# Attention in steps of four heads, with values in four column groups and softmax sums over pairs of key tiles

### Which function is being tuned?

```python
qkv = x @ w_qkv.T + b_qkv                      # x: (2, 2048, 1024); 32 query heads, 8 key/value heads of 32
q = apply_rope(q, 0); k = apply_rope(k, 0)
k = jnp.repeat(k, 4, axis=1); v = jnp.repeat(v, 4, axis=1)
scores = jnp.einsum('bhqd,bhkd->bhqk', q, k) / math.sqrt(32)
scores = jnp.where(causal[None, None, :, :], scores, jnp.float32(-1e+20))
attn = jax.nn.softmax(scores, axis=-1)
out = jnp.einsum('bhqk,bhkd->bhqd', attn, v)
x = _layernorm(x + (out @ w_o.T + b_o))
x = _layernorm(x + _L0_ffn_ref(x, up, down, perm))
```

### What was edited?

A step takes the four query heads that share a key/value head, so there are 16 groups of 40 steps. The columns of ones leave the value tiles: values are 32 columns wide and the four heads stand in four column groups of 32. The sums come from matmuls with a tile of ones over `pairs`, the sum of the probabilities of two successive key tiles, which POOL computes; they are issued every second step, at least three steps behind the scores. The exponentials of a step are two instructions of two heads, and `probs` has five slots of four heads. The sums take a PSUM bank of their own (`ps_l`), and `MB`, the banks for maxima, goes from 3 to 2. The units of maxima are now all placed between the four score matmuls, ahead of values and sums. `LEAD`, the steps by which the maxima run ahead, goes from 17 to 20, now counted in steps of four heads. Queries are loaded chunk by chunk, and sums are copied and stored apart from the outputs.

```diff
-SLOTS = 2
-NPAIR = B * H // 2
+NQ = B * KV
+GRP = H // KV
-RING = 4
-OB, MB = 1, 3
+RING = 5
+MB = 2
-LEAD = 17
+LEAD = 20
 LAG = 2
+SUM_LAG = 4
...
-BETWEEN = {0: (0, 0, 0, 0), 1: (0, 0, 0, 1), 2: (0, 1, 0, 1), 3: (1, 1, 0, 1), 4: (1, 1, 1, 1)}
...
+        pairs = sb("pairs", [P, 2, GRP, CH], F32)
...
         ps_s = ctx.enter_context(nc.psum_tensor("ps_s", [P, 2, 2, CH], F32))
-        ps_o = ctx.enter_context(nc.psum_tensor("ps_o", [P, OB, CH], F32))
+        ps_o = ctx.enter_context(nc.psum_tensor("ps_o", [P, CH], F32))
+        ps_l = ctx.enter_context(nc.psum_tensor("ps_l", [P, CH], F32))
         ps_m = ctx.enter_context(nc.psum_tensor("ps_m", [P, MB, CH], F32))
...
+                    act.wait_ge(added, 2 * ((x - RING) // 2 + 1))
+                for i in range(2):
+                    act.wait_ge(s_ready, 2 * x + i + 1)
+                    act.activation(probs[:, x % RING, 2 * i:2 * i + 2, off:CH], ps_s[:, i, :, off:CH], ACT.Exp,
+                                    scale=HD ** -0.5).then_inc(exp_done, 1)
...
+            def mask(x):
+                off = place(x)[3]
+                pool.wait_ge(exp_done, 2 * x + 2)
+                diagonal = probs[:, x % RING, :, off:off + P]
+                pool.affine_select(out=diagonal, in_=diagonal, compare_op=ALU.is_ge, fill=0.0, base=0,
+                                   pattern=[[0, GRP], [1, P]], channel_multiplier=-1).then_inc(masked, 1)
+
+            def add_pair(x):
+                _, c, kt, off = place(x)
+                first = place(x - 1)[3]
+                pool.wait_ge(exp_done, 2 * x + 2)
+                if kt * P >= c * CH:
+                    pool.wait_ge(masked, diagonals_to(x))
+                if x >= 5:
+                    pool.wait_ge(summed, x // 2 - 1)
+                if first < off:
+                    pool.tensor_copy(pairs[:, x // 2 % 2, :, first:off], probs[:, (x - 1) % RING, :, first:off])
+                for i in range(2):
+                    heads = slice(2 * i, 2 * i + 2)
+                    pool.tensor_tensor(pairs[:, x // 2 % 2, heads, off:CH], probs[:, (x - 1) % RING, heads, off:CH],
+                                       probs[:, x % RING, heads, off:CH], ALU.add).then_inc(added, 1)
+
+            for x in range(TOTAL):
+                _, c, kt, _ = place(x)
+                if kt * P >= c * CH:
+                    mask(x)
+                if x % 2 == 1:
+                    add_pair(x)
...
+            def values(x):
+                p, c, kt, off = place(x)
+                if kt == 0 and x:
+                    pe.wait_ge(o_copied, p * CPB + c)
+                pe.wait_ge(exp_done, 2 * x + 2)
+                if kt * P >= c * CH:
+                    pe.wait_ge(masked, diagonals_to(x))
+                for j in range(GRP):
+                    ins = pe.matmul(ps_o[j * HD:(j + 1) * HD, off:CH], v_st[:, p % 2, kt, :], probs[:, x % RING, j, off:CH],
+                                    start=(kt == 0), stop=ends_chunk(x), skip_group_check=True)
+                ins.then_inc(pv_done, 1)
+
+            def pair_sums(x):
+                p, c, kt, _ = place(x)
+                off = place(x - 1)[3]
+                if kt == 1 and x > 1:
+                    pe.wait_ge(l_copied, p * CPB + c)
+                pe.wait_ge(added, 2 * (x // 2 + 1))
+                for j in range(GRP):
+                    ins = pe.matmul(ps_l[j * HD:(j + 1) * HD, off:CH], ones[:, :], pairs[:, x // 2 % 2, j, off:CH],
+                                    start=(kt == 1), stop=ends_chunk(x), skip_group_check=True)
+                ins.then_inc(summed, 1)
...
+            for x in range(TOTAL + SUM_LAG):
+                p, ns = units_at(x) if x < TOTAL else (0, range(0))
+                done = 0
+                for j in range(GRP if x < TOTAL else 0):
+                    scores(x, j)
+                    upto = -(-len(ns) * (j + 1) // GRP)
+                    for n in ns[done:upto]:
+                        unit(p, n)
+                    done = upto
+                if 0 <= x - LAG < TOTAL:
+                    values(x - LAG)
+                if x - SUM_LAG + 1 > 0 and (x - SUM_LAG + 1) % 2 == 1:
+                    pair_sums(x - SUM_LAG + 1)
```

More of the change, by code:

```diff
@@ L303, in units_of_maxima @@
     for c in range(CPB):
-        mine = [(j, t, g) for t in range(c * TPC, (c + 1) * TPC) for g in range(c + 1) for j in range(2)]
+        mine = [(j, t, g) for t in range(c * TPC, (c + 1) * TPC) for g in range(c + 1) for j in range(GRP)]
         if c:
@@ L313, with units_before, units_at, step_of_rows @@
 assert NUNIT % MB == 0
-def units_before(step):
+def units_before(place):
     width = [CH - max(kt * P - c * CH, 0) for c, kt in STEPS]
     width = width[LEAD:] + width[:LEAD]
-    return NUNIT if step == NSTEP else (NUNIT - 1) * sum(width[:step]) // sum(width[:-1])
+    return NUNIT if place == NSTEP else (NUNIT - 1) * sum(width[:place]) // sum(width[:-1])
 EARLY = units_before(NSTEP - LEAD)
[L328 to L332, removed]
-BETWEEN = {0: (0, 0, 0, 0), 1: (0, 0, 0, 1), 2: (0, 1, 0, 1), 3: (1, 1, 0, 1), 4: (1, 1, 1, 1)}
-EARLY_ROWS = [c for c in range(CPB) if UNITS.index(("rows", c)) < EARLY]
+def units_at(x):
+    p, step = divmod(x, NSTEP)
+    if step < LEAD:
+        return p, range(units_before(NSTEP - LEAD + step), units_before(NSTEP - LEAD + step + 1))
+    if p + 1 < NQ:
+        return p + 1, range(units_before(step - LEAD), units_before(step - LEAD + 1))
+    return p, range(0)
+def step_of_rows(p, c):
+    n = UNITS.index(("rows", c))
+    return next((x for x in range(max(p - 1, 0) * NSTEP, TOTAL) if units_at(x)[0] == p and n in units_at(x)[1]), -1)
+def place(x):
+    p, step = divmod(x, NSTEP)
+    c, kt = STEPS[step]
+    return p, c, kt, max(kt * P - c * CH, 0)
+def ends_chunk(x):
+    return 0 <= x < TOTAL and x % NSTEP + 1 in CHUNK_END
 def attend(nc, qk_halves, v_keys, identity, w_o, perm, wo_hi, wo_lo, att_o, att_l, att_inv):
@@ L347, in sem @@
             return ctx.enter_context(nc.semaphore(name))
[L350 to L353, removed]
+        q_st = sb("q_st", [P, CPB, GRP, CH], F32R)
+        k_st = sb("k_st", [P, 2, S], F32R)
+        v_st = sb("v_st", [P, 2, QT, HD], F32)
+        probs = sb("probs", [P, RING, GRP, CH], F32)
+        pairs = sb("pairs", [P, 2, GRP, CH], F32)
         o_sb = sb("o_sb", [P, 2, CH], F32)
+        l_sb = sb("l_sb", [P, 2, CH], F32)
+        ones = sb("ones", [P, HD], F32)
         ident = sb("ident", [P, P], F32)
@@ L371, in attend @@
         ident_in = sem("ident_in")
-        loaded = [sem(f"loaded{i}") for i in range(SLOTS)]
+        q_loaded = [sem(f"q_loaded{c}") for c in range(CPB)]
+        kv_loaded = [sem(f"kv_loaded{i}") for i in range(2)]
         s_ready = sem("s_ready")
@@ L376, in attend @@
         pv_done = sem("pv_done")
+        added = sem("added")
+        summed = sem("summed")
         o_copied = sem("o_copied")
+        l_copied = sem("l_copied")
         o_stored = [sem(f"o_stored{i}") for i in range(2)]
+        l_stored = [sem(f"l_stored{i}") for i in range(2)]
         m_ready = sem("m_ready")
@@ L383, in attend @@
         dve_passed = sem("dve_passed")
-        pool_passed = sem("pool_passed")
         block = ctx.enter_context(nc.Block())
@@ L396, in attend, with diagonals_to @@
         NDIAG = CPB * TPC
[L397 to L407, removed]
+        Q_LOADS, KV_LOADS, ROW_LOADS = 2, 3, 2
+        def diagonals_to(x):
+            p, step = divmod(x, NSTEP)
+            return p * NDIAG + sum(kt * P >= c * CH for c, kt in STEPS[:step + 1])
@@ L409, in _ @@
         @block.sync
         def _(sp):
[L411 to L424, removed]
@@ L426, in load_rows, with load_q, load_kv @@
-            def load_rows(p, s, c):
+            def load_q(p, c):
+                b, g = divmod(p, KV)
+                heads = qk_halves[b, g * GRP:(g + 1) * GRP, :, :, c * CH:(c + 1) * CH]
+                sp.dma_start(q_st[0:HD, c, :, :].bitcast(F32), heads[:, 0:2].rearrange("h v i t -> (v i) h t")).then_inc(q_loaded[c], DMA)
+                sp.dma_start(q_st[HD:ROWS, c, :, :].bitcast(F32), heads.rearrange("h v i t -> (v i) h t")).then_inc(q_loaded[c], DMA)
+            def load_kv(p):
+                b, g = divmod(p, KV)
+                head = qk_halves[b, g + H].rearrange("v i t -> (v i) t")
+                sp.dma_start(k_st[0:2 * HD, p % 2, :].bitcast(F32), head).then_inc(kv_loaded[p % 2], DMA)
+                sp.dma_start(k_st[2 * HD:ROWS, p % 2, :].bitcast(F32), head[0:HD, :]).then_inc(kv_loaded[p % 2], DMA)
+                sp.dma_start(v_st[:, p % 2, :, :], v_keys[b, g]).then_inc(kv_loaded[p % 2], DMA)
@@ L428, in load_rows @@
+            def load_rows(p, c):
                 sp.wait_ge(m_used, p * NUNIT + UNITS.index(("rows", c)) + 1 + MB)
                 for half in range(2):
[L430 to L444, removed]
+                    first = half * GRP * TPC
@@ new lines, in load_rows, with store_o @@
```

(194 more changed lines are left out.)

23 lines of the change are left out of this document (13 added, 10 removed).

### What did one profiled run look like?

The page is one execution under the profiler, slowest core; times in us unless marked ns, Lnnn a source line. Parts: engine busy times, 40 slices in busy tenths (PEclk is TensorE's granted clock), DMA queues, the critical chain, the costliest instruction groups (busy, mean ns, idle before and its releaser), DMA issues. The chain is left out here.

```text
span 4016.8 us, 45949 instructions
## 1 busy us (share of the span) xinstructions
PE 3699.2 (92%) x15900; PEld 2052.9 (51%) x15900; DVE 2258.4 (56%) x4782; ACT 1596.5 (40%) x1812; POOL 913.1 (23%) x1010
## 2 busy tenths in 40 slices
PE   6989986999999999999999999999999688886996
PEld 5777774444444444444444444444444466663442
DVE  3222224666666666666666666666665277663544
ACT  2011011544444444444454454444455122224553
POOL 2334332000100000000000000000000355551676
PEclk9999996999999999999999999999999899898998
DMA  4333343211111121121121121121120445538562
GB/s 143 110 121 105 108 123 116 54 41 34 48 48 34 43 53 34 37 59 34 34 62 34 34 62 34 34 62 34 33 66 11 130 159 186 201 127 197 133 164 84
DMA packets 234213, 323.68 MB, mean 81 GB/s; under 512 B 116480, under 2 KB 125056, under 8 KB 224640
## 3 DMA queue, kind: packets, MB, share of 16 engines
q1 hardware_dynamic: 222336, 283.00, 25.6%
q0 software_dynamic: 11648, 37.76, 2.9%
HBM read 205.35 MB, written 114.29 MB: 80 GB/s over the span
## 5 line engine op out<-in xcount | busy, mean ns | idle before, releaser
L504 ACT ACTIVATE probs<-ps_s 128x1024 f32<-128x1024 f32 (+3 forms) x1280 | 1132.8, 896 | 1066.4 <-PE ps_s L637 1063.9
L555 DVE TENSOR_REDUCE part_max<-ps_m 128x1 f32<-128x512 f32 x1536 | 1006.6, 686 | 384.9 <-PE ps_m L609 370.1
L651 PE MATMUL ps_o<-probs,v_st 128*64 128x512 f32 (+3 forms) x5120 | 1210.9, 553 | 0.9
L609 PE MATMUL ps_m<-k_st,q_st 96*128 96x512 f32 (+3 forms) x2560 | 1041.1, 412 | 37.8 <-DMA v_st<-v_keys 36.0
L609 PEld LDWEIGHTS ps_m<-k_st,q_st 96*128 96x128 f32 x2560 | 485.9, 190 | 841.0 <-DVE part_max L555 451.3
L637 PE MATMUL ps_s<-q_st,k_st 98*128 98x512 f32 (+3 forms) x2560 | 821.8, 375 | 1.7 <-DVE wo_lo L582 1.7
L522 POOL TENSOR_SCALAR_AFFINE_SELECT probs<-probs 128x256 f32<-128x256 f32 x512 | 208.4, 407 | 2240.8 <-ACT probs L504 2240.8
L551 DVE CUSTOM_DVE_ANT_0 scratch<-ps_m,causal 128x128 f32<-128x128 f32 (+3 forms) x1024 | 490.3, 488 | 356.3 <-PE ps_m L609 342.7
L637 PEld LDWEIGHTS ps_s<-q_st,k_st 98*128 98x128 f32 x2560 | 468.8, 190 | 108.7 <-issue 55.5
L651 PEld LDWEIGHTS ps_o<-probs,v_st 128*64 128x64 f32 x5120 | 256.9, 135 | 345.0 <-issue 319.1
L262 PE MATMUL ps_qk<-x_hi,w_hi 128*128 128x512 f32 x640 | 258.3, 404 | 84.1 <-DVE prod L235 59.7
(11 more groups left out here) (87 smaller groups left out, 3128.8 us busy)
## 6 DMA issues: line engine op xcount, KB each, us to landing
qk_halves<-halves SPq DMA_DIRECT2D x160, 256.0 KB
q_st<-qk_halves SPq DMA_DIRECT2D x64, 512.0 KB, 7.8
x_in<-x_chunks SPq DMA_DIRECT2D x9, 2048.0 KB, 10.0
k_st<-qk_halves SPq DMA_DIRECT2D x32, 512.0 KB, 4.8
q_st<-qk_halves SPq DMA_DIRECT2D x64, 256.0 KB, 7.2
att_o<-o_sb SPq DMA_DIRECT2D x256, 64.0 KB
x_hi<-x_high SPq DMA_DIRECT2D x32, 512.0 KB, 4.9
x_lo<-z SPq DMA_DIRECT2D x32, 512.0 KB, 4.1
```

Of the source, the lines that this page charges most:

```text
L504: act.activation(probs[:, n % RING, :, off:CH], ps_s[:, n % 2, :, off:CH], ACT.Exp, scale=HD ** -0.5).then_inc(exp_done, 1)
L555: dve.tensor_reduce(part_max[:, j, t, g:g + 1], ps_m[:, n % MB, 0:w], AX.X, ALU.max).then_inc(m_used, 1)
L609: pe.matmul(ps_m[:, n % MB, 0:w], q_st[0:ROWS, s, j, t * P:(t + 1) * P], k_st[0:ROWS, s, g * CH:g * CH + w], start=True, stop=True).then_i ...
L651: ins = pe.matmul(ps_o[2 * HD * j:2 * HD * (j + 1), c % OB, off:CH], v_st[:, s, kt, :], probs[:, n % RING, j, off:CH], start=(kt == 0), st ...
```

### What were the times without the change?

| what | value |
|---|---|
| time, median of 3 runs | 4020.4 us (4017.38 to 4023.23) |
| the profiled execution's own time | 4018.6 us |
| span of the profiled execution | 4016.8 us |
| PE busy, share of span | 3699.2 us, 92% |
| DVE / ACT / POOL busy | 2258.4 / 1596.5 / 913.1 us |
| L651, values: busy, count | 1210.9 us, 5120 |
| L609, units of maxima: busy, count | 1041.1 us, 2560 |
| L637, scores: busy, count | 821.8 us, 2560 |
| from 1500 to 2000 us: PE / DVE / ACT / POOL busy | 498.73 / 325.59 / 245.76 / 42.33 us |
| granted TensorE clock, 800 to 3100 us | 1.00 of full speed |

### Did it help?

New time over old: 1.0145, so slower.

| | before | after |
|---|---|---|
| time, median of 4 runs each | 4020.61 us (4017.38 to 4023.23) | 4081.02 us (4069.6 to 4083.22) |
| span of the profiled execution | 4016.8 us | 4080.8 us |
| first unit of maxima starts | 668.8 us | 667.6 us |
| first exponential of a step starts | 709.5 us | 742.1 us |
| last copy of attend ends | 3129.8 us | 3190.8 us |

The kernel became slower: ratio 1.0145, 95% interval 1.0124 to 1.0165. The two profiled executions lose 61 us up to the end of attend, and 3 us more behind it. Of the 61 us, 33 are gone before the first step and 28 in the steps, which is 1.8 us for each of 16 groups (153.0 against 151.3).

What follows compares the result with a forecast made beforehand. Attention was taken as bound by the order of PE's instructions at full clock. Full steps +75, diagonal steps +20 and the start +10 made about +100 us, put at +75: 4095 us, range 3880 to 4190.

Steps and rivals of the forecast that it cites:

- the fifth unit of a full step: Maxima in attention: can't start before about 2.8 us into the step, where PE alone would be there at 2.0.
- The full steps: Attention, 24 per group over 16 groups: estimated 4.43 us each, 0.2 above now, +75 us in all.
- four column groups run as well as two: Values on PE: four heads would cost 1.01 us instead of 2.02; with cheaper sums, about 0.5 us off each step.
- The burst: Between the scores: all 4.8 units of a step come together, and the third must wait until DVE has read the first.
- The 4.43: Estimated us for a full four-head step: values end at 4.1 us and sums add 0.45 on average.
- The way to a gain that the forecast named: In attention, DVE hides the burst, PE's 270 us saving mostly survives, end near 3850 us; faster was given 0.37.
- The diagonal steps: Attention's masked steps: fewer values save, masks queueing behind POOL cost; +20 us together.
- Fewer values: Diagonal steps of attention: saves about 0.7 us a chunk.
- Masks that queue behind POOL's additions: Diagonal steps: masks wait behind additions of 2.4 us for each half, costing about 1 us a chunk.
- The units ahead of the first step: Start of attention: the longer run of maxima before the first step adds some 10 us.
- narrow units: Maxima in attention: many units are narrower than 512, so the sum of about +100 us was put at +75.

### Why was the prediction right: the lost bank took more than the change had saved?

**The main cause.** The four-head kernel gives one of three PSUM banks for the units of maxima to the softmax sums. With all its matmuls kept and the third bank given back (the sums added into the outputs' bank, which alters the result), it took 3707.1 us; the same kernel with two banks took 4078.6 us, and the kernel as changed 4081.0 us. The bank costs 371 us. Without that loss the change would have made the kernel about 312 us faster than before; with it, it became 60 us slower. The old kernel with two banks instead of three, and nothing else changed, went from 4019.1 to 4174.1 us, so the cost is not one of the four-head step alone.

**The mechanism** was forecast as it is. PE takes its instructions in order, so a unit that waits for a bank holds back the scores and values behind it. The prediction put the fifth unit of a full step at 2.8 us and the end of the values at 4.1; in the step read from the trace it is at 2.81 us, and the values run from 3.13 to 4.13 us. With three banks the fifth unit starts at 2.12 us. The Trainium skill ("Perfetto Trace Analysis", section "Matmuls") says that independent matmul groups should rotate through different PSUM banks so that the evacuation of one overlaps the next group's matmuls. By that rule a lost bank costs overlap, and the 371 us agree; the page gives no price for it.

**Where the time went.** A full step has all 512 columns, a diagonal step 512 to 128 of them; a group has 24 full and 16 diagonal steps. PE's timeline, from the first score of a step to that of the next, gives, in us over all 16 groups (for before, two steps of two heads count as one):

| | before | as changed | sums in the outputs' bank, two banks | the same with three banks |
|---|---|---|---|---|
| full steps | 1558 (4.06 each) | 1642 (4.28) | 1643 (4.28) | 1384 (3.60) |
| diagonal steps | 860 | 800 | 799 | 705 |

**The full steps** were forecast well. Their saving was put at about 0.5 us each, on the condition that four column groups run as well as two. They do: four heads' values hold PE for 0.88 to 1.00 us, where two heads' took 1.01, and the sums for 0.97 every second step. With three banks a full step takes 0.45 us less than before. The burst, in which units wait for one of two banks, was put at 0.7 us a full step (4.43 us instead of 3.72); the bank costs 0.67 (4.28 against 3.60). The difference, 0.2 us longer and 75 us in all, came out as 0.22 us and 84 us. The 4.43 itself isn't worked out: values that end at 4.1 us and 0.45 for sums make 4.55. That the average is lower fits the units narrower than 512 columns, but no run shows it by itself. The way to a gain that the forecast named, a burst that DVE hides and an end near 3850 us, would have needed two banks to be enough.

**The diagonal steps** were not. The forecast had them 20 us longer in all, they became 60 us shorter. Three terms were wrong. Fewer values were to save 0.7 us a chunk, 45 us; with three banks these steps take 155 us less than before, and what in the four-head step saves so much there was not separated. Masks that queue behind POOL's additions were to cost 1 us a chunk, 64 us; PE waited 3.4 us for masks and 0.4 us for the additions, and with three banks 3.5 and 0.9 us, though the steps are shorter there. The values of a diagonal tile come two steps after its scores, and POOL is busy for (1226.3 + 159.3 + 78.0) / 16 = 91.5 us of 153 in a group. And the lost bank, which the sum priced in the full steps alone, costs 94 us in the diagonal steps.

**The clock** is a small part of the bank's 371 us. With waits in it, PE was granted 0.98 to 0.99 between 1000 and 2500 us, and 1.00 with three banks; that is some 20 of those 1500 us, an estimate from the two readings.

**The units ahead of the first step** were put at 10 us and cost 33. Their number wasn't worked out: 83 units instead of 50. Before, the stretch from the first unit to the first copy of the output weights took 28.9 us, 0.58 per unit; after, 61.9 us, 0.745 per unit. So 33 more units make 19 us, and the lost bank, at 0.165 us on each of 83, makes 14. The units run at a granted clock of 0.50, the lower level of 1.2 GHz. The way from the first unit to the first exponential took 73.9 us with the sums in the outputs' bank and two banks, and 58.4 us with three.

**The sum.** The forecast added 75 us for full steps, 20 for diagonal ones and 10 for the start, and then took the total of 105 back to 75 for narrow units, without a working. Between the two profiled executions there are 84 us in full steps, -60 in diagonal ones, 32 before the first score, 5 behind the last step's first score and 3 after attend: 64 us, and 60 between the medians. That the forecast of 4095 us lies so near the 4081 measured is in part luck: the diagonal steps were 80 us better than forecast and the rest 39 us worse (the start 22, the full steps 9, the end 8), 41 us below the 105 together, and the 30 us taken off without a working cover most of that. The direction rests on the full steps, whose two terms the runs bear out.

**What the order of the units does** stays partly open. With up to two units moved behind the values and sums, still with two banks, the kernel took 4066.2 us, only 15 us less. So spreading the units in that way doesn't replace the bank, but in that kernel DVE's short instructions collided with POOL's additions, which may hide some of what the order is worth.

### What carries over to other kernels?

Before a change takes a PSUM bank for something new, work out what the tiles that lose it do: with producer and consumer at 0.24 and 0.65 us a tile, the second or third buffer decides how far the in-order engine runs ahead, and here it was worth 371 us, 354 of them in the steps, where the new tiling saved 326 us. A long block of other matmuls on PE lets the consumer empty only as many tiles as there are banks, so a longer block should want more banks; the runs compare two and three only. Price such a wait in every kind of step: here a quarter of it lay in the diagonal steps, which the forecast had left out. Count also the work that moves ahead of the pipeline's first step; it runs alone, and here at half the clock.

### What did the runs show of the hardware that was not expected?

- Four column groups of 32 with plain 32-bit floats run side by side: eight instructions of 512 columns hold PE for 0.88 us where more of the kind follow and for 1.00 us where a score with 128 columns of weights follows; four instructions (two column groups of 64), with a unit of 128 columns of weights behind them, held it for 1.01 us.
- Two DVE instructions on 128x16 elements in SBUF took up to 2.01 and 2.26 us, instead of 0.175, when one of POOL's additions in SBUF (2.33 us) was running, and ended within 0.1 us of it, in ten of ten cases between 1000 and 2400 us; DVE's reductions from PSUM kept their 0.69 us with and without POOL at work. The Trainium skill ("SBUF — State Buffer", section "Who interferes with whom") says that the port pair which VectorE and GpSimd share is locked by whoever comes first for its whole instruction, and that `tensor_reduce` never contends on trn2. By that rule the trace agrees: the cast and the two-input subtraction ended with POOL's instructions, the reductions didn't change.
- One such collision made a gap of 4.24 us on PE, from 1624.6 to 1628.9 us, and the granted clock read 1.00 from 1610 to 1620 us, 0.87 and 0.79 in the next two stretches of 10 us, and 1.00 again from 1640 us. Units and scores behind the gap started 0.42 us apart (1630.33, 1630.75) and not 0.24. This wait on PE so cost more than its own length. Without the sums' matmuls the clock was 0.94 from 1000 to 1500 us with two banks, and 1.00 with three.
